# A two-layer decoder on one core: first loads reordered, the stretch between its two loops and its last stage rewritten

### Which function is being tuned?

```python
x = _layernorm(x + _L0_attn_ref(x, ...))             # 16 heads of 64, causal
x = _layernorm(x + _L0_xattn_ref(x, ctx_1024, ...))  # 16 heads of 8
x = _layernorm(x + _L0_ffn_ref(x, weight, gamma, beta))
x = _layernorm(x + _L1_attn_ref(x, ...))
x = _layernorm(x + _L1_xattn_ref(ctx_1024, x, mask, ...))
x = _layernorm(x + _L1_ffn_ref(x, Wg, We, be))       # 8 experts, the top 2 kept
...
def _L0_ffn_ref(x, weight, ln_gamma, ln_beta):
    xn = (x - mu) * rsqrt(var + 1e-3) * ln_gamma + ln_beta
    beta = mean(abs(weight))
    w_q = clip(round(weight / (beta + 1e-5)), -1.0, 1.0)
    gamma = max(abs(xn))               # over all of xn: every sequence is needed first
    xq = clip(xn * 128 / gamma, ...)
    return (xq @ w_q) * (gamma * beta / 128)
...
def _L1_ffn_ref(inputs, Wg, We, be):
    topw, sel = top_k(inputs @ Wg.T, 2)
    cw = sum(one_hot(sel, 8) * softmax(topw)[..., None], axis=-2)
    y = einsum('bsd,eod->bseo', inputs, We) + be
    return einsum('bseo,bse->bso', y, cw)
```

### Which lines change?

The first group of `x` is loaded first, then the constants and the part of the weights that queries and keys need; each engine waits for what it reads. The last group's cross attention is a function of its own, `last_cross`: its scores lie in the bank pairs `pb`, `pc`, `pa` and again `pb`, and what follows it, the norms included, is done for tiles 0 and 1, then 2, then 3. The maximum over partitions is a TensorE product of a matrix of ones with the peaks on a diagonal, followed by a reduction on VectorE. The weight's sum and its quantisation are placed within the first loop (GpSimd's reduction after the second pass, VectorE's part after the pass with `g == 2`). Group 0's input to the feed-forward part is made and turned in `last_cross`. `x2` and its statistics are written straight to `state` and `fstat`, and the copies are gone. The experts of the last group, `finish`, use three bank pairs, a whole tile each, and each tile is normed and stored by itself.

```diff
 WEIGHTS_A = [
-    ("q0", INNER), ("k0", INNER), ("v0", INNER), ("o0", INNER),
-    ("xq", D), ("xk", D), ("xv", D), ("xo", D), ("bq0", NP), ("bk0", NP), ("bxq", 1), ("bxk", 1),
+    ("q0", INNER), ("k0", INNER), ("bq0", NP), ("bk0", NP), ("v0", INNER), ("o0", INNER),
+    ("xq", D), ("xk", D), ("xv", D), ("xo", D), ("bxq", 1), ("bxk", 1),
     ("rv0", INNER), ("ro0", D), ("rxv", D), ("rxo", D),
 ]
...
+HEAD_A = 2 * INNER + 2 * NP
+WIDE_A = HEAD_A + 2 * INNER
...
-        LOADED_A = 7 * 16
+        LOADED_A = 5 * 16
         LOADED_B = LOADED_A + 2 * 16
...
+            sp.dma_start(x_in[:, :, :], x_v[0]).then_inc(x_loaded.sem, 16)
+            sp.dma_start(cst[:, :], consts).then_inc(consts_loaded.sem, 16)
+            sp.dma_start(wts[:, 0:HEAD_A], weights_a[:, 0:HEAD_A]).then_inc(head_loaded.sem, 16)
+            for dst, src in ((cst16[:, :], consts16), (wts[:, WIDE_A:AN], weights_a[:, WIDE_A:AN]),
+                             (mask8[:, :], mask_t), (wts_ab[:, :], weights_ab), (be_sb[:, :], be)):
                 sp.dma_start(dst, src).then_inc(loaded.sem, 16)
-
-            sp.dma_start(wts[:, 2 * INNER:WIDE], weights_a[:, 2 * INNER:WIDE]).then_inc(loaded_late.sem, 16)
+            sp.dma_start(wts[:, HEAD_A:WIDE_A], weights_a[:, HEAD_A:WIDE_A]).then_inc(loaded_late.sem, 16)
             for g in range(G):
...
-            sp.wait_ge(peak_done.sem, G + peak_done.lead)
+            sp.wait_ge(ox_made.sem, ox_made.at(G - 1, 3))
+            sp.wait_ge(x1b_ready.sem, x1b_ready.at(G - 1, 1))
             sp.dma_start(wts[:, WIDE:BN], weights_b[:, WIDE:BN]).then_inc(loaded.sem, 16)
...
+            for t in range(TILES):
+                sp.wait_ge(x6_ready.sem, x6_ready.at(G - 1, t + 1))
+                sp.dma_start(out_v[G - 1][:, t, :], x6[:, t, :]).then_inc(stored.sem, 16)
+            sp.wait_ge(stored.sem, 16 * (G - 1 + TILES) + stored.lead)
...
             pass_a(None, G - 1, G - 2)
-            pass_a(None, None, G - 1)
-            pe.wait_ge(loaded.sem, LOADED_B)
-            pe.wait_ge(ones_set.sem, 1)
+
...
+            def last_cross(x):
+                scored = (pb, pc, pa, pb)
+                parts = (((0, 1), pc), ((2,), pa), ((3,), pb))
+
+                def scores_x(t):
+                    if t == 0:
+                        pe.wait_ge(qx_kept.sem, qx_kept.at(x, 1))
+                        pe.wait_ge(kx_kept.sem, kx_kept.at(x, 1))
+                        pe.wait_ge(vx_masked.sem, vx_masked.at(x, 1))
+                    if t == 1:
+                        pe.wait_ge(s_shifted.sem, s_shifted.at(x, TILES))
+                    if t == 2:
+                        pe.wait_ge(z_kept.sem, z_kept.at(x, TILES))
+                    if t == 3:
+                        pe.wait_ge(px_kept.sem, px_kept.at(x, 1))
+                    for j in range(2):
+                        for rows in range(2):
...
+                def turn_zx(part):
+                    tiles, bank = parts[part]
+                    pe.wait_ge(zx_ready.sem, zx_ready.at(x, tiles[-1] + 1))
+                    pe.wait_ge(px_kept.sem, px_kept.at(x, part + 2))
+                    for t in tiles:
+                        last = pe.transpose(bank[:, t * P:(t + 1) * P], zx[:, t, :], ident)
+                    last.then_inc(zx_turned.sem, 1)
+
+                def project_x(part):
+                    tiles, bank = parts[part]
+                    pe.wait_ge(zxt_ready.sem, zxt_ready.at(x, part + 1))
+                    for t in tiles:
+                        last = pe.matmul(bank[:, 512 + t * P:512 + (t + 1) * P], tx[:, t * P:(t + 1) * P], w("xo"),
+                                         start=True, stop=True)
+                    last.then_inc(ox_made.sem, 1)
...
+                scores_x(0)
+                scores_x(1)
+                scores_x(2)
+                turn_x(0)
+                turn_x(1)
+                scores_x(3)
+                attend_x(0)
+                turn_x(2)
+                attend_x(1)
+                attend_x(2)
+                turn_x(3)
+                turn_zx(0)
+                turn_zx(1)
+                project_x(0)
+                attend_x(3)
+                project_x(1)
+                turn_zx(2)
+                project_x(2)
+
+                pe.wait_ge(xn_ready.sem, xn_ready.at(0, 1))
+                turn(pe_, nrm, xn_turned)
+                pe.wait_ge(setup.sem, 2)
+                pe.wait_ge(peak_local.sem, 1)
+                pe.matmul(pd[:, 0:P], ones[:, :], fold[:, D:2 * D], start=True, stop=True).then_inc(peak_all.sem, 1)
...
+                            if i == 2 and m is None:
+                                turn_cn()
...
+            def finish(f):
+
+                def experts(t):
+                    if t == 3:
+                        pe.wait_ge(e_scaled.sem, e_scaled.at(f, 1))
+                    bank = (pb, pc, pa, pb)[t]
+                    for c in range(2):
+                        last = pe.matmul(bank[:, 512 * c:512 * c + 512], tx[:, t * P:(t + 1) * P],
+                                         w("exp", 512 * c, 512 * c + 512), start=True, stop=True)
+                    last.then_inc(e_made.sem, 1)
+
+                pe.wait_ge(x5_ready.sem, x5_ready.at(f, 1))
+                turn(pe_, x5, x5_turned)
+                pe.wait_ge(x5t_ready.sem, x5t_ready.at(f, 1))
+                for t in range(TILES):
+                    last = pe.matmul(pd[:, E8 * t:E8 * t + E8], tx[:, t * P:(t + 1) * P], w("gate"),
+                                     start=True, stop=True)
+                last.then_inc(gate_made.sem, 1)
+                experts(0)
+                experts(1)
+                pe.wait_ge(cw_ready.sem, cw_ready.at(f, 1))
+                for t in range(TILES):
+                    last = pe.transpose(pe_[0:E8, t * P:(t + 1) * P], cw[:, t, :], ident)
+                last.then_inc(cw_turned.sem, 1)
+                experts(2)
+                pe.wait_ge(cwt_ready.sem, cwt_ready.at(f, 1))
+                for t in range(TILES):
+                    last = pe.matmul(pe_[:, t * P:(t + 1) * P], cwt[:, t * P:(t + 1) * P], be_sb[:, :],
+                                     start=True, stop=True)
+                last.then_inc(be_made.sem, 1)
+                experts(3)
+
+            finish(G - 1)
 
...
+                exps_x(0)
+                keep_px(0)
+                exps_x(1)
+                keep_px(1)
+                exps_x(2)
+                keep_px(2)
+                exps_x(3)
+                keep_px(3)
+                keep_zxt(0, (0, 1), pc)
+                keep_zxt(1, (2,), pa)
+                root(0, r2_ready, "eps5", mvx, rstdx, rstd2, (0, 1))
+                keep_zxt(2, (3,), pb)
+                root(1, r2_ready, "eps5", mvx, rstdx, rstd2, (2,))
+                root(0, stat3, "eps3", x2_means(x), x2_roots(x), rstd3, (0, 1))
+                root(2, r2_ready, "eps5", mvx, rstdx, rstd2, (3,))
+                root(1, stat3, "eps3", x2_means(x), x2_roots(x), rstd3, (2,))
+                root(2, stat3, "eps3", x2_means(x), x2_roots(x), rstd3, (3,))
...
+            act.activation(fold[:, D:2 * D], w("ffn"), ACT.Abs, accum_out=ffs[:, 0:1]).then_inc(weight_sum.sem, 1)
...
+            def normalised(own, n):
+                for t in range(TILES):
+                    last = pool.tensor_scalar(nrm[:, t, :], x2(n)[:, t, :], x2_means(n)[:, t, 0:1],
+                                              x2_roots(n)[:, t:t + 1], ALU.subtract, ALU.mult)
+                own(last)
+                own(pool.tensor_tensor(nrm[:, :, :], nrm[:, :, :], tiled(w("rfg"), TILES), ALU.mult))
+                pool.tensor_tensor(nrm[:, :, :], nrm[:, :, :], tiled(w("rfb"), TILES), ALU.add).then_inc(xn_ready.sem, 1)
+
...
+                normalised(own, 0)
+                pool.wait_ge(peak_kept.sem, peak_kept.at(x, 1))
+                for part, tiles in enumerate(((0, 1), (2,))):
+                    some = slice(tiles[0], tiles[-1] + 1)
+                    pool.wait_ge(rstd3.sem, rstd3.at(x, part + 1))
+                    for t in tiles:
+                        last = pool.tensor_scalar(y[:, t, :], x2(x)[:, t, :], x2_means(x)[:, t, 0:1],
+                                                  x2_roots(x)[:, t:t + 1], ALU.subtract, ALU.mult)
+                    own(last)
+                    own(pool.tensor_tensor(y[:, some, :], y[:, some, :], tiled(w("rfg"), len(tiles)), ALU.mult))
+                    pool.tensor_tensor(y[:, some, :], y[:, some, :], tiled(w("rfb"), len(tiles)),
+                                       ALU.add).then_inc(peak_done.sem, 1)
+                own.done()
+
...
+            pool.wait_ge(weight_sum.sem, 1)
+            pool.partition_all_reduce(ffs[:, 2:3], ffs[:, 0:1], P, bass.bass_isa.ReduceOp.add).then_inc(scale_step.sem, 1)
             for g in range(1, G - 1):
                 pass_a(g + 1, g, g - 1)
             pass_a(None, G - 1, G - 2)
...
-            pool.wait_ge(peak_local.sem, 1)
-            pool.wait_ge(weight_sum.sem, 1)
```

(129 more changed lines are left out.)

261 lines of the change are left out of this document (191 added, 70 removed).

### Where does the old version spend its time?

One profiled execution on the slowest core, in us unless ns is written; L12 is line 12 of the kernel. 1 busy time (PEld: TensorE's weight loads), 2 busy tenths in 40 slices (PEclk: granted clock), 3 DMA queues, 4 the chain that ended last, 5 costly groups with the idle time before them and its releaser, 6 DMA issues.

```text
span 2746.2 us, 74596 instructions
## 1 busy us (share of the span) xinstructions
PE 2465.3 (90%) x32624; PEld 1584.4 (58%) x32624; DVE 1824.9 (66%) x4229; ACT 1346.4 (49%) x2339; POOL 586.4 (21%) x583
## 2 busy tenths in 40 slices
PE   6999999999999943899999999999999999999995
PEld 3666666666666632565565565555655655656643
DVE  4777888787888732566666666666666666666654
ACT  3455555555555521555554555545555555455451
POOL 1232222333233322122122022112112112112110
PEclk9999999999999955999999999999999999999996
DMA  2000000000000000000000000000000000000000
GB/s 70 11 11 13 10 10 10 14 10 13 10 10 10 6 31 20 5 2 9 2 10 9 2 9 9 2 9 9 10 2 9 10 1 9 9 1 9 6 2 8
DMA packets 29220, 28.23 MB, mean 10 GB/s; under 512 B 1241, under 2 KB 26081, under 8 KB 28513
## 3 DMA queue, kind: packets, MB, share of 16 engines
q1 hardware_dynamic: 28896, 23.47, 2.8%
HBM read 19.27 MB, written 4.19 MB: 9 GB/s over the span
## 4 chain that ended last, share of the span: by engine, by line
PE 70%; DVE 18%; ACT 8%; issue 2%; POOL 1%; DMA 0%; SPq 0%; DVEq 0%; ACTq 0%; POOLq 0%
PE pa L720 5%; PE pd L479 4%; PE pb L753 4%; PE pa L415 4%; PE pa L772 4%; PE pc L419 4%; PE pe L813 4%; PE pc L693 4%; PE pc L740 3%; PE pc L673 3%; PE pb L505 2%; PE pd L764 2%; PE pa L430 2%; PE pc L451 2%; PE pa L673 2%
## 5 line engine op out<-in xcount | busy, mean ns | idle before, releaser
L1344 POOL TENSOR_TENSOR sq<-kt 128x512 f32<-128x512 f32 x128 | 133.4, 1042 | 719.2 <-ACT kt L1098 527.7
L720 PE MATMUL pa<-wts,vblk 128*128 128x512 f32 x512 | 245.8, 602 | 0.0
L1264 POOL TENSOR_TENSOR va<-va,small 128x1024 f32<-128x1024 f32 x64 | 121.8, 1904 | 561.8 <-DVE small L1427 561.8
L1681 DVE SCALAR_TENSOR_TENSOR y<-pe,small,y 128x128 f32<-128x128 f32 x448 | 157.1, 351 | 81.9 <-PE pe L813 68.3
L1626 DVE TENSOR_TENSOR st<-pc,small 128x1024 f32<-128x1024 f32 x128 | 155.8, 1217 | 83.7 <-PE pc L740 69.1
L1119 ACT ACTIVATE st<-st,small 128x1024 f32<-128x1024 f32 x128 | 146.8, 1147 | 117.8 <-DVE st L1626 117.8
L740 PEld LDWEIGHTS pc<-qt,kt 64*64 64x64 f32 x8192 | 131.1, 134 | 73.0 <-issue 46.5
L813 PE MATMUL pe<-wts,tx 128*128 128x512 f32 x256 | 149.2, 666 | 24.7 <-ACT kq L1056 12.2
L753 PE MATMUL pb<-va,st 128*64 128x65 f32 x4096 | 151.6, 225 | 11.9 <-DVE sq L1637 11.5
L720 PEld LDWEIGHTS pa<-wts,vblk 128*128 128x128 f32 x512 | 91.7, 190 | 118.8 <-issue 103.3
L1113 ACT ACTIVATE va<-pa 128x1024 f32<-128x1024 f32 x128 | 130.0, 1016 | 58.7 <-PE pa L720 58.5
(11 more groups left out here) (233 smaller groups left out, 5418.0 us busy)
## 6 DMA issues: line engine op xcount, KB each, us to landing
x_in<-x SPq DMA_DIRECT2D x16, 256.0 KB, 2.8
c_in<-ctx_t SPq DMA_DIRECT2D x16, 256.0 KB, 2.7
c_in<-ctx SPq DMA_DIRECT2D x16, 256.0 KB, 3.1
out<-zx SPq DMA_DIRECT2D x16, 256.0 KB, 2.4
wts<-weights_a SPq DMA_DIRECT2D x2, 1024.0 KB, 9.3
wts<-weights_b SPq DMA_DIRECT2D x1, 2048.0 KB
wts<-weights_a SPq DMA_DIRECT2D x1, 969.0 KB
wts<-weights_b SPq DMA_DIRECT2D x1, 807.5 KB
```

The lines of the kernel that those rows point to most:

```text
L720: last = pe.matmul(pa[:, 512 * h:512 * h + 512], kvt[:, b, :], w("yv", 512 * h, 512 * h + 512), start=True, stop=True)
L1681: last = dve.scalar_tensor_tensor(y[:, t, :], made, weight, y[:, t, :], ALU.mult, ALU.add)
```

### What were the times without the change?

| | before |
|---|---|
| median of three runs | 2748.67 us |
| the profiled execution | 2748.22 us |
| its span in the profile | 2746.2 us |
| mean granted TensorE clock | 0.961 of 2.4 GHz |
| busy: PE, DVE, ACT, POOL | 2465.3, 1824.9, 1346.4, 586.4 us |
| chain of waits, share by engine | PE 70%, DVE 18%, ACT 8%, issue 2%, POOL 1% |

### What was expected?

Two loops with TensorE nearly always busy were taken to stay almost unchanged, with savings in three serial stretches: 10 + 42 + 11 - 1, about 62 to 64 us off, giving 2685 us, range 2677 to 2696.

### Did it help?

New time over old: 0.9764, so faster.

The changed kernel takes 2681.62 us (median of four runs, 2680.48 to 2685.51) against 2748.36 us for the kernel before (median of four runs, 2747.16 to 2750.54): a ratio of 0.9764, with a 95% interval from 0.9751 to 0.9776. That is 66.7 us less; 2685 us had been predicted. Its profiled execution took 2681.97 us, with a span of 2679.9 us and a mean granted clock of 0.977.

A forecast was written before the change was run, and what follows sets the result against it.

The forecast's parts named there:

- Start: Ahead of the first loop: x and the constants loaded first are there at 5 to 6 us; 10 us off.
- The change leaves the loops almost as they are: Both loops: TensorE nearly always busy, almost unchanged; GpSimd's reduction in the first loop may give 1 us back.
- Middle: Between the loops: tiles overlap, 7 us remain before quantisation, at about 1013 instead of 1054; 41 us off, context 1 to 2 more.
- End: First expert product to last norm, 32.7 us: new order overlaps TensorE and VectorE; 11 us off.
- The rival: Second loop's first pass: rewritten middle leaves TensorE at half clock, some 85 us of products doubled; about 2765 us; slower: 0.01.

### Why the sum was right and three of its terms were not

The change made the kernel 66.7 us faster (0.9764 of the time before). The main cause is the stretch between the two loops. From the residual sum of the last group's self attention to the quantisation it now takes 44.3 us instead of 86.9, which is 42.6 us less. The smaller part, 16.0 us, lies ahead of the last residual sum of the cross attention: its four tiles overlap on three pairs of banks, TensorE's clock comes back, and they take 17.5 us less, while 1.6 us more go by ahead of them. The larger part, 26.6 us, lies behind it: GpSimd's reduction, its idle times and group 0's input have left the chain (20.5 us), and norms and peaks are made by tiles (6.1 us). The end gives 20.4 us more, the start and the first loop together 1.0, and the second loop 2.3. The forecast of 2685 us was 3.4 us off, which is less than two of its terms were off by themselves.

- **Start, forecast 10 us: held.** x loaded first put ScalarE's first work at 4.85 us instead of 15.26, and the first group's residual sum came 11.4 us earlier. With x put back behind the weights the kernel took 2691.4 us, 9.8 more than the 2681.6 of the changed one.
- **"The change leaves the loops almost as they are", with 1 us given back: wrong.** This is the step that failed. The first loop lost 12.1 us between its first group and its fifteenth, more than the start had gained; the step to the sixteenth then took 56.9 us instead of 58.7. A pass takes 59.9 us instead of 59.3. Three copies (0.85 us) were taken off GpSimd, which was not the limit, and so its `tensor_tensor` begins earlier and falls on VectorE's norm, for which TensorE then waits: 2.09 us instead of 1.22. With copies that nobody reads put back the passes were 59.3 us again and the last group's residual sum came 6.65 us earlier. The kernel took 2677.7 us, 4.0 us less than the changed one, which by itself would be no more than its runs differ by. The rest of the loss, about 4 us above that pace, lies in the two passes around the weight's quantisation, whose seven operations stand on VectorE ahead of the next pass. They delay it by 1.6 us; in the pass behind, the norm takes 3.21 us, beside three of GpSimd's `tensor_tensor`, and the clock is at 0.57 from 194 to 198 us. With x put back behind the weights the norm was as long, but the clock stayed at full, and that pass took 61.1 us instead of 62.7. No run tried the quantisation in another place.
- **Middle, forecast 41 us and 1 to 2 behind it: the mechanism held, the size was some 2 us short.** Measured were 42.6 us and 2.3 in the second loop. The overlap was forecast as bound by TensorE at half clock, about 5.9 us a tile, with the last residual sum near 1006 us. It came at 1001.0, since with three sets of scores in a row the clock rose to full. (The 5.9 us are scores, transposition and the product with the values; turning the result and the projection add 0.8 a tile at half clock.) With the tiles made one after another the kernel took 19.4 us more, 18.3 of them in this stretch, and the clock stood at 0.50 through it. From the last residual sum to the quantisation 7 us were forecast and 9.5 measured, against 36.1 before. The GpSimd reduction itself is a small part of that: with it put back alone the stretch took 13.0 us, 3.5 more, and the kernel 6.7 more, because the idle time behind it is hidden once group 0's input is made ahead. That the input made ahead and the norms by tiles bring the rest is read from the chain of waits; no run put them back.
- **End, forecast 11 us, measured 20.4: mis-sized.** The forecast counted the 32.7 us between the first expert product and the last norm, took products of 2.08 us at half clock, and held VectorE behind three tiles of experts and the bias product. Two things were not in it. The first expert product no longer waits for the weights that mix the experts and for the bias product, and comes 4.7 us after the norm instead of 12.6. And the clock came back: the second and third tile took 1.88 us instead of 4.16, and VectorE was held for 1.9 us; an estimate from the half-clock times of three tiles, the turn (1.0) and the bias product (2.1) gives about 8. With the old end put back the kernel took 24.4 us more, 20.5 of them in this stretch. That the clock has a share of its own was shown by filler products in that old end: they added work and made the stretch 6.0 us shorter.
- **The rival, a slower middle with TensorE at half clock through the first pass of the second loop: did not come.** The clock was at 0.50 from 1020 to 1040 us, where group 0 runs alone, and at 1.00 from 1060 us on.

That the sum came so close is in part luck, because the errors had opposite signs: the loss in the first loop was set 11 us too low (9 with its last step), the gains 9 us too low at the end, 2 in the middle and 1 at the start.

The Trainium skill, "SBUF — State Buffer", section "Who interferes with whom", says that VectorE and GpSimd share one pair of ports, that a `tensor_scalar` on VectorE can take it, and that whichever comes second is blocked for the whole instruction. The trace agrees for GpSimd's `tensor_tensor`: the norm that overlapped it ended 0.08 us after it did. For GpSimd's `tensor_scalar` it does not show such a block: the same norm took 1.22 us wholly beside it, against 1.11 with GpSimd idle. There the measurement decides.

### What carries over to other kernels?

Removing work from an engine off the chain moves what it does next. Before such a change, look at what lies beside its next operations on the engine that sets the pace; here 0.85 us saved on GpSimd cost 0.6 us in every full pass of the loop. When a serial stretch is to be costed, TensorE's products should be priced at both clocks: overlap that fills TensorE's gaps paid twice here, once by hiding the products and once by halving them. A one-time piece of work put into a loop has to be looked at too: seven small operations on VectorE delayed their pass by 1.6 us, about their own time, and the pass behind was slower as well. And a median a few microseconds off says little about a small edit; the stretch that it touches says more.

### What did the runs show of the hardware?

- The granted clock of TensorE fell to half in the gaps around the barrier and came back with dense work: with three sets of scores back to back the next transposition took 1.23 us instead of 1.97. In the old end, filler products brought the expert products from 2.08 to 1.13 us.
- GpSimd's `tensor_tensor` of 128x512 elements lengthened a group of four `tensor_scalar` of 128x128 on VectorE by about 0.9 us (2.09 instead of 1.22). GpSimd's `tensor_scalar` lengthened the same group by 0.1 us (1.22 instead of 1.11).
- GpSimd's custom reduction takes 0.38 us itself, but 5.6 to 7.2 us of idle time stood ahead of it, and behind it, after two copies that ran at once, 6.9 us ahead of the next `tensor_scalar`.
